# Rotated q and k kept whole in fp32 up to the transpose, two heads to a transpose, in a one-core adaLN transformer layer

**Profile.** One profiled execution on the slowest core, in us unless ns is written; L12 is line 12 of the kernel. 1 busy time (PEld: TensorE's weight loads), 2 busy tenths in 40 slices (PEclk: granted clock), 3 DMA queues, 4 the chain that ended last, 5 costly groups with the idle time before them and its releaser, 6 DMA issues.

```text
span 660.7 us, 12500 instructions
## 1 busy us (share of the span) xinstructions
PE 628.4 (95%) x3349; PEld 489.6 (74%) x3349; DVE 444.6 (67%) x937; ACT 547.3 (83%) x1147; POOL 440.6 (67%) x397
## 2 busy tenths in 40 slices
PE   4598999999999999999999999999999999998997
PEld 3476777777877787878777777778787877666896
DVE  6474767767676777666767677676767776566672
ACT  3578898888889888889898888888888888778685
POOL 1658586877868686869686868788686867543120
PEclk9698999999999999999999999999999999999999
DMA  8211333333333332332323333333323323322211
GB/s 235 52 34 33 74 74 82 82 81 81 81 78 68 81 81 61 76 73 65 80 65 81 80 81 81 81 81 81 81 65 82 80 54 77 85 65 51 72 41 48
DMA packets 35161, 49.62 MB, mean 75 GB/s; under 512 B 14128, under 2 KB 24384, under 8 KB 35136
## 3 DMA queue, kind: packets, MB, share of 16 engines
q1 hardware_dynamic: 35136, 49.31, 32.9%
HBM read 21.24 MB, written 2.36 MB: 36 GB/s over the span
## 4 chain that ended last, share of the span: by engine, by line
PE 86%; DMA 4%; ACT 3%; DVE 3%; issue 1%; POOL 1%; SPq 1%; DVEq 0%; POOLq 0%
PE o_ps L1027 16%; PE o_ps L1017 12%; PE unit_ps L970 10%; PE score_ps L998 9%; PE score_ps L1000 9%; PE unit_ps L979 7%; PE unit_ps L959 6%; PE unit_ps L944 4%; PE unit_ps L946 3%; PE unit_ps L945 3%; PE o_ps L1083 3%; DMA o_t<-recip_rows 1%; PE unit_ps L974 1%; DMA recip_rows<-recip 1%; ACT k_hi L599 1%
## 5 line engine op out<-in xcount | busy, mean ns | idle before, releaser
L537 POOL TENSOR_TENSOR probs_lo<-probs,probs_hi 128x512 fp32r<-128x512 f32 x160 | 202.6, 1287 | 43.8 <-ACT probs_hi L675 43.8
L787 DVE TENSOR_REDUCE w_all<-unit_ps 128x2 f32<-128x512 f32 x256 | 166.2, 681 | 68.2 <-PE unit_ps L970 67.0
L672 ACT ACTIVATE probs<-score_ps 128x512 f32<-128x512 f32 x256 | 149.6, 591 | 34.8 <-PE score_ps L1000 34.4
L959 PE MATMUL unit_ps<-ident_r,qk_rot 128*128 128x128 f32 x640 | 166.8, 287 | 7.4 <-ACT k_lo L601 4.7
L523 POOL TENSOR_TENSOR rot_sum<-rot_a,rot_b 128x512 f32<-128x512 f32 (+1 forms) x96 | 105.0, 1100 | 94.1 <-DVE rot_b L779 93.4
L959 PEld LDWEIGHTS unit_ps<-ident_r,qk_rot 128*128 128x128 f32 x640 | 119.2, 193 | 45.9 <-issue 29.6
L527 POOL TENSOR_TENSOR qk_rot<-rot_sum,qk_rot 128x512 fp32r<-128x512 f32 (+1 forms) x96 | 115.3, 1214 | 23.2 <-ACT qk_rot L622 23.2
L998 PE MATMUL score_ps<-q_hilo,k_hi 128*128 128x512 f32 x256 | 105.7, 413 | 6.1 <-ACT probs_hi L675 2.8
L1000 PE MATMUL score_ps<-q_him_all,k_lo 65*128 65x512 f32 x256 | 101.7, 397 | 0.0
L604 ACT ACTIVATE q_hilo<-unit_ps 128x512 fp32r<-128x512 f32 x128 | 76.1, 594 | 25.8 <-PE unit_ps L959 25.7
L1017 PE MATMUL o_ps<-probs,v_whole 128*65 128x512 f32 x192 | 96.4, 592 | 0.0
(11 more groups left out here) (107 smaller groups left out, 995.5 us busy)
## 6 DMA issues: line engine op xcount, KB each, us to landing
q_him_all<-q_hilo SPq DMA_DIRECT2D x64, 256.0 KB
o_t<-recip_rows SPq DMA_DIRECT2D x64, 256.0 KB, 3.8
o_un<-o_un SPq DMA_DIRECT2D x32, 256.0 KB, 2.9
out_x<-w_all SPq DMA_DIRECT2D x16, 128.0 KB, 1.8
xa<-in_L_attn_x SPq DMA_DIRECT2D x3, 640.0 KB, 7.3
q_him_all<-neg_max_t SPq DMA_DIRECT2D x64, 4.0 KB
w_all<-in_L_attn_Wq SPq DMA_DIRECT2D x1, 512.0 KB, 5.4
w_sb<-in_L_ffn_w SPq DMA_DIRECT2D x2, 256.0 KB, 3.0
```

What stands on the lines that cost most here:

```text
L537: pool.tensor_tensor(probs_lo[s % 2][:, jc, :, :], probs[s % 2][:, jc, :, :], probs_hi[s % 2][:, jc, :, :].bitcast(F32), ALU.subtract).the ...
L672: ins = act.activation(probs[s % 2][:, jc, :, :].rearrange("p h i -> p (h i)"), score_ps[jc][:, :], ACT.Exp, scale=SCALE)
L787: dve.tensor_reduce(neg_max[u[1] // 4][:, first:first + C], ps[:, :].rearrange("p (c j) -> p c j", c=C), AX.X, ALU.max, negate=True).then_ ...
L959: ins = pe.matmul(ps[:, part * P:(part + 1) * P], qk_rot[:, ch, first + h, :, :].rearrange("p t d -> p (t d)"), ident_r[:, :], start=True, ...
```

**Old kernel.**

| | before |
|---|---|
| median time | 662.33 us |
| the profiled execution | 662.56 us |
| its span | 660.7 us |
| TensorE (PE) busy | 628.4 us, 95% |
| VectorE (DVE) busy | 444.6 us, 67% |
| ScalarE (ACT) busy | 547.3 us, 83% |
| GpSimd (POOL) busy | 440.6 us, 67% |
| PE on the chain of work that ended last | 86% of the span |
| of it the transposes at L959 | 6% of the span |
| L527 on POOL, the subtraction for the low parts | 115.3 us in 96 instructions |
| PE's waits between 100 and 560 us | 0.7 us and 0.6 us, one of each |

**Reference program.**

```python
h = _layernorm(x) * (1 + ca) + sa
q = (h @ Wq) -> 16 heads of 64;  k, v = (h @ Wkv) -> 4 heads of 64 each
q = q * cos + _rotate_half(q) * sin
k = k * cos + _rotate_half(k) * sin
attn = softmax(q k^T * SCALE);  x = x + ga * ((attn v) @ Wo + bo)
h = _layernorm(x) * (1 + cb) + sb
x = x + gb * (gelu(h @ bw1^T + b1) @ bw2^T + b2)
```

**Patch.** Rotated q and k are kept as one fp32 value. GpSimd's addition writes it straight to qk_rot; ScalarE's copy and GpSimd's subtraction ahead of the transpose are gone. A transpose (fp32, against the fp32 identity) now takes two heads of 64 columns, so that a unit qt holds four heads and a single unit kt all four of k. Behind it, ScalarE copies the high parts out of PSUM and VectorE subtracts them from the same bank for the low parts (the new words kl and ql of the table). For k the copies of the high part to the other half of the partitions are made from SBUF. The DMA of the high parts of q (q_him) is issued in two pieces a quarter. The slots' order and the banks of the units are set anew; the word un, before always first in a slot, is placed by the table.

```diff
 SLOTS = [
-    "m s4 m s5 S0 S1 s6 mul0 s7 xT0 m xT0 mul1 m qt4 m qt4 m",
-    "S0 qt4 qt4 m mT1 qkv02 S1 s8 m qt5 qt5 m qkv12 qt5 m m m qt5",
-    "m m S0 s9 qt6 s10 s11 qt6 recip1 m qt6 m S1 qt6 m qkv00 mT2 qkv10 m",
-    "S0 qt7 s12 qt7 S1 m qt7 s13 qt7 m m m mul2 m mul3 kt0 m kt0",
-    "m m kt0 m s14 kt0 s15 kt1 m kt1 kt1 m kt1 m S0 S1 yT0 yT0 yT0 mT3",
-    "stats yT0 S0 S1 qkv01 qt0 m zT0 qt0 m qt0 m qt0 m qt1 qt1 m zT0 qt1 m qt1 s0 recip0",
-    "S0 s1 rstd s2 s3 S1 qkv11 qt2 m qt2 m qt2 m qt2 m mT0 m qt3 m",
-    "S0 S1 qt3 m qt3 norm m m m m qt3 m",
+    "s4 s5 s6 S0 xT0 un m mul0 mul1 S1 qt2 xT0 qt2 m m qt2 m qt2 m m",
+    "un s7 S0 m ql2 mT1 qkv02 S1 s8 m qkv12 m m m m",
+    "m s9 un s10 S0 s11 recip1 S1 m qt3 qt3 qkv00 m m ql3 mT2 qt3 qt3 m m qkv10",
+    "S0 m s12 m kt0 s13 m un S1 m m m mul2 mul3",
+    "yT0 s14 kt0 kt0 un kt0 m m m yT0 s15 S0 S1 kl0 yT0 m m m mT3",
+    "un S0 qt0 m qt0 yT0 qt0 m stats qt0 m m ql0 S1 zT0 zT0 m recip0 m qkv01",
+    "S0 rstd m s0 s1 S1 m s2 m s3 un qkv11 m m qt1 qt1 m mT0",
+    "qt1 qt1 S0 un m ql1 m m m m norm S1 m",
 ]
+BANKS = "3012021201230231302312302303120312"
...
-LATE_UNITS = ([("qt", s) for s in range(4, PAIRS)] + [("s", h) for h in range(4, HEADS)] + [("mT", q) for q in range(1, 4)])
+LATE_UNITS = ([("qt", 2), ("qt", 3)] + [("s", h) for h in range(4, HEADS)] + [("mT", q) for q in range(1, 4)])
...
-        rot_sum = [sb(f"rot_sum{i}", [P, 8, DH]) for i in range(2)]
-        qk_rot = sb("qk_rot", [P, C, QK, 2, DH], F32R)
+        qk_rot = sb("qk_rot", [P, C, QK, DH])
...
-                sp.wait_ge(q_ready, st.count(8, 2 * quarter + 2, batch))
-                sp.dma_start(q_him[quarter % 2][0:DH, :, :].bitcast(F32),
-                             q_hilo[st.par(batch)][0:DH, 4 * quarter:4 * quarter + 4, :].bitcast(F32)).then_inc(q_him_in[quarter], 16)
+                if st.attn and exps_come_last(quarter):
+                    sp.wait_ge(probs_ready, st.count(16, 4 * ((quarter + 2) % 4) + 4))
+                else:
+                    sp.wait_ge(q_hi_ready, st.count(8, 2 * quarter + 2, batch))
+                for h in range(2):
+                    sp.dma_start(q_him[quarter % 2][0:DH, h::2, :].bitcast(F32),
+                                 q_hilo[st.par(batch)][h * DH:h * DH + DH, 4 * quarter + h:4 * quarter + 4:2, :]
+                                 .bitcast(F32)).then_inc(q_him_in[quarter], 16)
...
-            def rotation(st, ch, n, part):
+            def rotation(st, ch, n):
 
                 k, heads = QKV_ORDER.index((ch, n)), 4 if n == 2 else 8
-                total = rot_sum[k % 2][:, 0:heads, :]
-                high, low = (qk_rot[:, ch, 8 * n:8 * n + heads, i, :] for i in range(2))
-                if part == 0:
-                    pool.wait_ge(rot_parts, st.count(6, k + 1, 1))
-                    if st.number != -1 or k >= 2:
-                        pool.wait_ge(rot_ready, st.count(6, k - 1, 1))
-                    pool.tensor_tensor(total, rot_a[k % 2][:, 0:heads, :], rot_b[k % 2][:, 0:heads, :],
-                                       ALU.add).then_inc(rot_summed, 1)
-                if part == 1:
-                    pool.wait_ge(rot_high, st.count(6, k + 1, 1))
-                    pool.tensor_tensor(low, total, high.bitcast(F32), ALU.subtract).then_inc(rot_ready, 1)
+                pool.wait_ge(rot_parts, st.count(6, k + 1, 1))
+                pool.tensor_tensor(qk_rot[:, ch, 8 * n:8 * n + heads, :], rot_a[k % 2][:, 0:heads, :],
+                                   rot_b[k % 2][:, 0:heads, :], ALU.add).then_inc(rot_ready, 1)
 
             def step(st):
                 for s in range(TAIL_SLOTS if st.tail else PAIRS):
...
-                            rotation(st, *w[1:], 0)
-                            k = QKV_ORDER.index(w[1:])
-                            if not st.attn and 1 <= k <= 3:
-                                rotation(st, *QKV_ORDER[k - 1], 1)
-                        if w == ("scores", 1):
-                            for w in rotated(st, s, False):
-                                rotation(st, *w, 1)
-                    for w in rotated(st, s, True):
-                        if QKV_ORDER.index(w) >= 3:
-                            rotation(st, *w, 1)
+                            rotation(st, *w[1:])
...
                 if kind == "kt":
 
-                    high = ps[0:DH, :].rearrange("p (g i) -> p g i", g=2)
-                    for half in range(2):
-                        act.activation(k_hi2[par][half * DH:half * DH + DH, 2 * u[1]:2 * u[1] + 2, :], high,
+                    for h in range(2):
+                        own = slice(h * DH, h * DH + DH)
+                        act.activation(k_hi2[par][own, h::2, :], ps[own, :].rearrange("p (g i) -> p g i", g=2),
                                        ACT.Copy).then_inc(k_hi_ready, 1)
-                    act.activation(k_lo1[par][0:DH, 2 * u[1]:2 * u[1] + 2, :],
-                                   ps[DH:P, :].rearrange("p (g i) -> p g i", g=2), ACT.Copy).then_inc(k_lo_ready, 1)
+                    for h in range(2):
+                        own, other = slice(h * DH, h * DH + DH), slice(P - DH - h * DH, P - h * DH)
+                        act.wait_ge(k_hi_ready, st.count(4, h + 1, 1))
+                        act.activation(k_hi2[par][other, h::2, :], k_hi2[par][own, h::2, :].bitcast(F32),
+                                       ACT.Copy).then_inc(k_hi_ready, 1)
                 if kind == "qt":
-                    act.activation(q_hilo[par][:, 2 * u[1]:2 * u[1] + 2, :],
-                                   ps[:, :].rearrange("p (h i) -> p h i", h=2), ACT.Copy).then_inc(q_ready, 1)
+                    for h in range(2):
+                        own = slice(h * DH, h * DH + DH)
+                        act.activation(q_hilo[par][own, 4 * u[1] + h:4 * u[1] + 4:2, :],
+                                       ps[own, :].rearrange("p (h i) -> p h i", h=2), ACT.Copy).then_inc(q_hi_ready, 1)
                 if kind == "mT":
                     quarter = u[1]
                     if st.number != (-1, 0, None, None)[quarter]:
...
-            def rotation_high(st, ch, n):
-
-                k, heads = QKV_ORDER.index((ch, n)), 4 if n == 2 else 8
-                act.wait_ge(rot_summed, st.count(6, k + 1, 1))
-                act.activation(qk_rot[:, ch, 8 * n:8 * n + heads, 0, :], rot_sum[k % 2][:, 0:heads, :],
-                               ACT.Copy).then_inc(rot_high, 1)
...
                     if st.number != -1 or k >= 2:
-                        dve.wait_ge(rot_summed, st.count(6, k - 1, 1))
+                        dve.wait_ge(rot_ready, st.count(6, k - 1, 1))
...
+            def k_low(st):
+
+                u = ("kt", 0)
+                ps, par = unit_ps[bank(st, PLACE[u])], st.par(1)
+                dve.wait_ge(unit_full, nth_unit(st, PLACE[u]))
+                for h in range(2):
+                    own = slice(h * DH, h * DH + DH)
+                    dve.wait_ge(k_hi_ready, st.count(4, h + 1, 1))
+                    dve.tensor_tensor(k_lo1[par][0:DH, h::2, :], ps[own, :].rearrange("p (g i) -> p g i", g=2),
+                                      k_hi2[par][own, h::2, :].bitcast(F32), ALU.subtract).then_inc(k_lo_ready, 1)
+
+            def q_low(st, n):
+
+                u = ("qt", n)
+                ps, par = unit_ps[bank(st, PLACE[u])], st.par(ahead(u))
+                dve.wait_ge(unit_full, nth_unit(st, PLACE[u]))
+                for h in range(2):
+                    own, other = slice(h * DH, h * DH + DH), slice(P - DH - h * DH, P - h * DH)
+                    heads = slice(4 * n + h, 4 * n + 4, 2)
+                    dve.wait_ge(q_hi_ready, st.count(8, 2 * n + h + 1, ahead(u)))
+                    dve.tensor_tensor(q_hilo[par][other, heads, :], ps[own, :].rearrange("p (h i) -> p h i", h=2),
+                                      q_hilo[par][own, heads, :].bitcast(F32), ALU.subtract).then_inc(q_lo_ready, 1)
...
                 if kind == "kt":
-                    pe.wait_ge(k_lo_ready, st.count(2, u[1] + 1, of))
+                    pe.wait_ge(k_lo_ready, st.count(2, 2, of))
                 if kind == "qt":
-                    pe.wait_ge(q_ready, st.count(8, u[1] + 1, of))
+                    pe.wait_ge(q_lo_ready, st.count(8, 2 * u[1] + 2, of))
...
 
-                    first = 2 * u[1] + (HEADS if kind == "kt" else 0)
-                    if (st.number, kind, u[1], part) == (-1, "kt", 0, 0):
-                        pe.wait_ge(ident_r_ready, 1)
-                    if (kind, u[1], part) == ("kt", 0, 0):
+                    first = HEADS if kind == "kt" else 4 * u[1]
+                    if (kind, part) == ("kt", 0):
                         pe.wait_ge(rot_ready, st.count(6, 2, 1))
                     if (kind, u[1], part) == ("qt", 0, 0):
                         pe.wait_ge(rot_ready, st.count(6, 4, 1))
-                    if (kind, u[1], part) == ("qt", 4, 0):
+                    if (kind, u[1], part) == ("qt", 2, 0):
```

(59 more changed lines are left out.)

**Effect.** New time over old: 0.988, so faster.

The changed kernel takes 654.4 us (median of 4 runs, 653.3 to 656.0) against 662.8 us of the kernel before on the same chips: a ratio of 0.988, 95% interval 0.984 to 0.992.

A forecast was written before the change was run, and what follows sets the result against it. The prediction took TensorE to bound the kernel: 662.3 us less 9.6 for transposes and 1.5 for the start, plus 2 of new waits, gives 653 us, 8 times in 10 between 643 and 663 us.

The forecast's parts named there:

- TensorE bounds the kernel, so count its stream: Middle of the kernel: TensorE busy all of a 100 us stretch at full clock, so time in its stream counts.
- The old transpose costs 0.07 us, the new one 0.11 us, so 9.6 us are saved: TensorE's stream: 640 old transposes removed save 44.8 us, 320 new ones cost 35.2 us; 9.6 us saved.
- 2 us of new waits in all: Whole kernel: VectorE's added subtractions, and banks held for a copy and a subtraction in turn, add 2 us of waits.
- the way to a slower end: Score units and bank reuse: VectorE's late subtractions stall TensorE by 1 us an element, giving 669 us.
- VectorE's load as a share: Per element: ten added subtractions, 6 us in some 36, take VectorE from 70% to about 87% busy.
- Its price: VectorE's new subtractions from PSUM: each about 0.6 us, by the nearest row, a multiplication that reads PSUM.
- A shorter chain in the first step gives 1 to 2 us: First step, where TensorE idles: a shorter chain from rotation to transpose may give 1 to 2 us.
- ScalarE's and GpSimd's relief is worth nothing in the middle: Middle of the kernel: ScalarE and GpSimd lose work, which by itself is worth nothing there.

**Why the prediction came near, and which steps of it failed.**

The forecast was 653 us and the measured time is 654.4 us, but that the sum held is luck: its terms for the waits, for the transposes and for the start were all too small, and they cancelled. The main cause of the outcome has two halves. In the even steps of the middle, 320 fp32 transposes in place of 640 fp32r ones take 0.81 us a batch element off TensorE's stream, but 0.78 us of it is given back, because VectorE, now busy 90 us in 100, delivers the normalised tokens and the row maxima late at the start of every element: such a step took 35.06 us before and 35.03 us after. With VectorE's subtractions cut short and nothing else changed but a fill at the start, the kernel took 642.4 us and an even step 34.25 us. So the 6.5 us between the two profiled executions come from elsewhere: 4.0 us from the start and 4.1 us from the first three attention steps, in which TensorE of the kernel before waits longer for ScalarE and GpSimd, less an end that became 2.0 us longer. This second half is read from the traces; no run changed it by itself.

- **TensorE bounds the kernel, so count its stream.** Right for the middle: in the kernel before it was busy 100 us in 100, and between 146 and 531 us no wait of its matmuls is listed. The first three attention steps, where it waits, are not in the sum.
- **The old transpose costs 0.07 us, the new one 0.11 us, so 9.6 us are saved.** Near, and somewhat small. The 0.07 us was read from a single transpose between two matmuls of 512 columns. Even steps without listed waits take 35.06 us with 40 old transposes and 34.25 us with 20 new ones; with 0.11 us for a new one (2.2 us a step; two in a row and a product of 0.23 us behind them take 0.46 us in the changed kernel, from 306.79 to 307.25 us) an old one comes to (0.81 + 2.2) / 40 = 0.075 us. TensorE's timeline of the kernel before shows where it costs more: two in a row take 0.17 us from 322.78 to 322.95 us, and a pair of 256-column matmuls behind one takes 0.29 us instead of 0.23 us. The saving over 16 elements comes to 13.0 us, not 9.6. The Trainium skill, "TensorE: Matmul & The Clock Gate", section "Back-to-back issue gap", says that in a stream the spacing is set by the weight load and the matmul together, and gives about 81 ns for 128 columns; the measured average of 75 ns is 7% lower.
- **2 us of new waits in all.** The step that failed most. The waits cost 0.78 us in each of 14 steps, 10.9 us, and what follows the last of them became 2.0 us longer. The prediction named the engine and the manner, VectorE and banks held until it is done; it even gave 1 us an element as the way to a slower end. It counted VectorE's load as a share (87% and so not full) where what counted was one place of the step, in which VectorE has some 5 us of work in a row and TensorE needs the end of it. Its price was also low: 0.6 us was the mean of a group of two shapes; the 512-element shape alone took 0.686 us before, and the subtraction takes 0.689 us.
- **The normalisation, which the prediction didn't look at.** Of the 0.78 us, 0.47 us came from where it stood: behind the subtractions it ran beside one of GpSimd's, and its second operation took 1.44 instead of 0.35 us. With this one word moved a slot earlier, and all subtractions kept, the kernel took 648.5 us and an even step 34.56 us. It was as slow in the kernel before (a mean of 920 ns over 24 of them), where VectorE had room for it.
- **A shorter chain in the first step gives 1 to 2 us.** Right in kind, too small: TensorE had waited 2.72 us for GpSimd's low part and 4.69 us for ScalarE's six copies of k there, and the first attention step begins 2.8 us sooner; counted to the xn transposes it is 4.0 us. The transposes on TensorE are not what gives it: with their new number and kind put into the old kernel alone, the second xn transpose of the first attention step began at 37.0 us, against 37.7 us before and 33.7 us in the changed kernel.
- **ScalarE's and GpSimd's relief is worth nothing in the middle.** Failed for the first attention steps, for which the sum had no term. There TensorE of the kernel before waited 2.55 us at once for ScalarE's probabilities, with the clock at 0.50 for some 3 us soon after; in the changed kernel that wait was 0.70 us and the clock stayed up, and the first three steps together became 4.1 us shorter. For the even steps it is doubtful. With the new number of transposes put into the old kernel alone, the time was 655.5 us and an even step 34.79 us, with TensorE's loads waiting for ScalarE's copies; so in the old arrangement, too, most of the 0.81 us would have gone to waits. What the relief of ScalarE and GpSimd and what the new order gives was not told apart, in the first steps or in the even ones.

The sum in the terms as measured, on the profiled executions: 14 x -0.81 = -11.3 us for the transposes, 14 x 0.78 = +10.9 us for the waits for VectorE, -4.0 us at the start, -4.1 us in the first three attention steps, +2.0 us at the end: -6.5 us, from 660.7 to 654.2 us. The longer end fits the wait of 2.28 us for the normalisation behind the MLP's gates in the last attention step, 0.71 us before. That wait is not made by the low parts of q, as it was 2.25 us with these cut short; it was 0.71 us with TensorE's transposes alone changed. What makes it was not tried by itself.

**What to carry to other kernels.**

Before you divide a time by the number of periods, see whether the periods are alike: here three uneven steps of fourteen held nearly all that the steps gained, and the mean over all made an old transpose look dearer (0.084 us) than the even steps do (0.075 us). When work moves to an engine with room on average, lay out the one stretch in which its results are due: a high share turns a delay that was free into a wait. Then look at what stands beside it on the other engines, as here one word of the order gave back 60% of the wait.

**What the runs showed of the hardware.**

- VectorE's normalisation of 128x128 fp32 from SBUF (subtract and multiply by values per partition) took 0.35 us alone and 1.44 us when it began 0.1 us ahead of a GpSimd subtraction of 1.29 us, ending right behind that one; moved out of its way, none of 64 took over 0.35 us. The Trainium skill, "SBUF — State Buffer", section "Who interferes with whom", says that VectorE in its 2-port modes and GpSimd hold a shared pair of ports for a whole instruction and block each other; the trace agrees in the time that was lost, though it doesn't show which of the two held the ports (VectorE's operation began first and was still the one that took longer).
- An fp32 transpose of 128 columns costs 0.11 us of TensorE's stream, alone or two in a row, at the places read here; an fp32r one against the identity 0.06 us between matmuls of 512 columns, 0.17 us for two in a row, and 0.075 us on average over the even steps (an estimate from the lengths of the steps).
- VectorE's subtraction from PSUM takes 0.689 us for 64x512 elements, and a multiplication from PSUM 0.686 us for 128x512: half the partitions are no cheaper.
- In the kernel before, TensorE waited 2.55 us up to 58.23 us and 0.24 us a microsecond later, and then the granted clock was 0.50 of full speed (1.2 instead of 2.4 GHz) from 60.5 to 63.5 us: the instructions from 60.26 to 63.57 us, 3.31 us, take 1.96 us in a later step. In the changed kernel, with a wait of 0.70 us at that place, the clock stayed at 1.00.
